# Edge ranking by masks and running sums, and dense stretches in three pieces, in a four-layer graph network kernel

### What does this kernel compute?

```python
# edges (src, dst), edge_type in 0..39; N = 6250, E = 106250, D = 128
# layer 0: relations
S   = segment_sum(h[src], dst * 40 + type).reshape(N, 40, D)
agg = einsum('nrd,rdf->nf', S, relation_weights) + cnt @ rFeatures
h   = agg * deg_isqrt
x   = layernorm(x + relu(h + h @ loop_weight))
# layer 1: attention, 4 heads of 64
h     = (x @ W).reshape(N, 4, 64);  a_src, a_dst = scores of h
alpha = softmax over the edges of a target of leaky_relu(a_src[src] + a_dst[dst])
out   = relu(segment_sum(h[src] * alpha, dst) + bias)
x     = layernorm(x + out @ fc_w + fc_b)
# layer 2: attention, 4 heads of 32
out = attention sum of proj[src] + x @ W_skip + bias
x   = layernorm(x + elu(out))
# layer 3: six routing rounds over the edges, then layernorm
```

### What was edited?

Ranking: the target tile of each edge is held as bf16; 49 tensor_scalar instructions write a byte mask for each tile; ScalarE sums 38 of the masks and VectorE the other 11; two matmuls give totals and first ranks. Then, for each tile, a running sum over the mask gives candidate ranks in PSUM and a predicated copy takes them where the mask is set. This is done first for the first 128 of 831 columns, and then for the rest. All is in one block with the scatters and the y table: the first 128 scatters wait only for the first 128 columns' rows; the y table starts after the second part, since its buffers share memory with the masks. The x and weight loads are issued on SyncE after the edges.

Dense stretches: the four phases (product, layer norm, table) between layers 0 and 1, and again between layers 1 and 2, become one block, `dense_layer`. Node tiles go in fours through TensorE without a staging copy (ScalarE moves the transposes out of PSUM, VectorE reads the products), and layer norm is done in three pieces (tiles 0-15, 16-31, 32-49), so that the next product works on one piece while another is normalised. The identity is added to the loop weight in place of adding h; the layer-1 bias and relu ride on ScalarE's move; the layer-2 bias is added to the skip part when it is read. GpSimd copies the scores. The loops are written out straight.

```diff
-            hot = sb("hot", [P, 2, RB, NT], bf16, tmp)
-            placed = sb("placed", [P, 2, RB, NT], fp32, tmp)
+            eq = wide[:].bitcast(u8)[:, 0:NT * EJP].rearrange("p (t j) -> p t j", t=NT)
...
-                        nc.tensor.matmul(pre, tri[:], hot[:, s], start=True, stop=False)
-                        for d in range(1, RB):
-                            nc.tensor.matmul(pre[:, d:RB, :], ones[:], hot[:, s, 0:RB - d, :],
-                                             start=False, stop=d == RB - 1)
-                        for j in range(RB):
-                            last = nc.tensor.matmul(ps[:, 2 * s + 1, 0:NT], ones[:], hot[:, s, j, :],
-                                                    start=j == 0, stop=j == RB - 1)
...
+                    for t in range(NT):
+                        v.tensor_scalar(eq[:, t, :], tile_b[:], float(t), None, ALU.is_equal).then_inc(s_hot, 1)
+                    dve.wait_ge(s_hot, NT)
+                    v.tensor_reduce(cnt[:, NA:NT], eq[:, NA:NT, :], AX.X, ALU.add).then_inc(s_cnt, 1)
...
+                    def scan(t, a, b, out):
+                        v.tensor_tensor_scan(out, one.broadcast_to([P, b - a]), eq[:, t, a:b], base[:, t:t + 1],
+                                             ALU.mult, ALU.add).then_inc(s_scan, 1)
+                    def take(t, a, b, data, done):
...
+                        v.copy_predicated(rank[:, a:b], eq[:, t, a:b], data).then_inc(s_cp, 1)
...
+                    for t in range(NA):
+                        act.wait_ge(s_hot, t + 1)
+                        if t:
+                            act.wait_ge(s_cnt_a, t)
+                        nc.scalar.activation(junk[:], eq[:, t, :], ACT.Copy, accum_out=cnt[:, t:t + 1])\
+                          .then_inc(s_cnt_a, 1)
...
                     for j in range(EJ):
+                        if j == 0:
+                            pool.wait_ge(s_row, 1)
+                        if j == CUT:
+                            pool.wait_ge(s_row, 2)
                         nc.gpsimd.indirect_dma_start(
...
-        def attention_tables(name, ph, f, w_in, s_in, d_in, skip_in, t_tab, a_src, a_dst, skip, split):
+        PIECES = ((0, 16), (16, 32), (32, NTP))
+        FOURS = [(a, min(a + 4, NTP)) for a in range(0, NTP, 4)]
...
+                    for g in range(4):
+                        add(g)
+                    centre(0)
+                    for g in range(4, 8):
+                        add(g)
+                    variance(0)
+                    centre(1)
+                    scale(0)
+                    for g in range(8, NG):
+                        add(g)
+                    variance(1)
+                    centre(2)
+                    scale(1)
+                    read(0)
+                    variance(2)
+                    read(1)
+                    scale(2)
+                    for g in range(2, NG):
+                        read(g)
...
-                attention_tables("t1", ph, F1, w1, att_s.rearrange("h f -> (h f)"), att_d.rearrange("h f -> (h f)"),
-                                 None, t1_tab, a_src, a_dst, None, True)
+                dense_layer("d1", ph, True, 1, F1, loopw, None, None, w1, att_s.rearrange("h f -> (h f)"),
+                            att_d.rearrange("h f -> (h f)"), None, None, t1_tab, a_src, a_dst, None)
```

More of the change, by code:

```diff
@@ L148, in gnn_resnorm_kernel @@
         with Phase() as ph:
+            CUT = 128
+            CARRY = 512 // CUT
+            NA = 38
+            XG = -(-NTP // 4)
+            GRP = R * D // 512
+            WRAP = 2
+            UN = 4
+            GROUPS = NTP * GRP // UN
+            YS = 3
             row_i = sb("row_i", [P, EJP], i32, ph)
@@ new lines, in gnn_resnorm_kernel @@
+            nch_f = sb("nch_f", [P, NT], fp32, ph)
+            nch_i = sb("nch_i", [P, NT], i32, ph)
+            ends = sb("ends", [P, NT], fp32, ph)
+            end_col = sb("end_col", [NT, 1], fp32, ph)
+            chunk_no = sb("chunk_no", [NT, NCH], fp32, ph)
+            past = sb("past", [NT, NCH], fp32, ph)
+            npr_f = sb("npr_f", [P, NT], fp32, ph)
+            npr_i = sb("npr_i", [P, NT], i32, ph)
+            pair_ends = sb("pair_ends", [P, NT], fp32, ph)
+            odd = sb("odd", [P, NT], fp32, ph)
@@ L522, in _ @@
                 @block.tensor
                 def _(pe):
+                    pe.wait_ge(s_id, 1)
+                    pe.wait_ge(s_cnt, 1)
+                    pe.wait_ge(s_cnt_a, NA)
+                    nc.tensor.matmul(ps[:, 6, 0:NT], onesf[:], cnt[:], start=True, stop=True)
+                    nc.tensor.matmul(ps[:, 6, 64:64 + NT], tri[:], cnt[:], start=True, stop=True).then_inc(s_tot, 1)
+                    pe.wait_ge(s_id, 2)
+                    pe.wait_ge(s_x, 32)
+                    pe.wait_ge(s_base, 1)
@@ new lines, in _ @@
+                    for m in range(XG):
+                        a, b = 4 * m, min(4 * m + 4, NTP)
+                        if m >= 2:
+                            pe.wait_ge(s_xt, m - 1)
+                        for t in range(a, b):
+                            last = nc.tensor.transpose(ps[:, 6 + m % 2, (t - a) * P:(t - a + 1) * P],
+                                                       x_sb[:, t, :], ident[:])
+                        last.then_inc(s_xtp, 1)
+                    pe.wait_ge(s_xt, XG)
@@ new lines, in _ @@
+                    pe.wait_ge(s_ec, 1)
+                    nc.tensor.matmul(ps[0:NT, 6, 0:1], ends[0:1, :], onesf[0:1, 0:1], start=True, stop=True)\
+                      .then_inc(s_ec, 1)
+                    pe.wait_ge(s_past, 1)
+                    for c in range(2):
+                        nc.tensor.matmul(ps[0:1, 4 + c, 0:NCH // 2], onesf[0:NT, 0:1],
+                                         past[:, c * NCH // 2:(c + 1) * NCH // 2], start=True, stop=True)\
+                          .then_inc(s_tile, 1)
@@ new lines, in _ @@
+                    pe.wait_ge(s_pe, 1)
+                    nc.tensor.matmul(ps[0:NT, 6, 2:3], pair_ends[0:1, :], onesf[0:1, 0:1], start=True, stop=True)
+                    nc.tensor.matmul(ps[0:NT, 6, 3:4], odd[0:1, :], onesf[0:1, 0:1], start=True, stop=True)\
+                      .then_inc(s_pc, 1)
+                    pe.wait_ge(s_pp, 1)
+                    nc.tensor.matmul(ps[0:1, 7, 0:NPAIR], onesf[0:NT, 0:1], pair_past[:, 0:NPAIR],
+                                     start=True, stop=True)
@@ L524, in _ @@
+                    nc.tensor.matmul(ps[:, 0, 0:NPAIR + 1], odd_rows[:], pair_past[:], start=True, stop=True)\
+                      .then_inc(s_pt, 1)
+                    pe.wait_ge(s_free, 1)
                     pe.wait_ge(s_w, 48)
@@ L946, in attention_tables @@
             wide = hf + 2 * HEADS + (D if skip_in is not None else 0)
-            wts = sb(f"wts_{name}", [P, 1, wide], fp32, ph)
-            att = sb(f"att_{name}", [P, 2, hf], fp32, ph)
-            prod = sb(f"attw_{name}", [P, 2, hf], fp32, ph)
-            rows = sb(f"rows_{name}", [P, 2, hf + HEADS], fp32, ph)
-            if split:
+            NG = len(FOURS)
+            RS = 3
+            turn_a, made_a, turn_b = ((0, 1), (2, 3), (4, 5)) if first else ((0, 1, 2, 3), (4, 5), (6, 7))
@@ new lines, in dense_layer @@
+            made_b = (6, 7, 0, 1, 2, 3) if first else (0, 1, 2, 3, 4, 5)
+            feats = acc[:, :, 0:k * D]
+            st_a = sb(f"stationary_a_{name}", [P, 2, k, 4 * P], fp32, ph)
+            st_b = sb(f"stationary_b_{name}", [P, 2, 4 * P], fp32, ph)
+            fc = sb(f"fc_{name}", [P, k, D], fp32, ph)
+            wts = sb(f"wts_{name}", [P, wide], fp32, ph)
+            att = sb(f"att_{name}", [P, 2, hf], fp32, ph)
+            attw = sb(f"attw_{name}", [P, 2, hf], fp32, ph)
+            rows = sb(f"rows_{name}", [P, RS, 4, hf + 2 * HEADS], fp32, ph)
@@ new lines, in dense_layer @@
+            s_ma = sem(f"products_made_{name}", ph)
+            s_c = sem(f"products_added_{name}", ph)
+            s_cen = sem(f"centred_{name}", ph)
+            s_sq = sem(f"squared_{name}", ph)
+            s_var = sem(f"variances_{name}", ph)
+            s_std = sem(f"deviations_{name}", ph)
+            s_nrm = sem(f"normalized_{name}", ph)
+            s_tb = sem(f"x_turned_{name}", ph)
+            s_sb = sem(f"x_stationary_{name}", ph)
+            s_mb = sem(f"rows_made_{name}", ph)
@@ L964, in attention_tables @@
+            s_rows = sem(f"rows_ready_{name}", ph)
+            s_as = sem(f"scores_copied_{name}", ph)
+            s_all = sem(f"score_parts_ready_{name}", ph)
+            s_ps = sem(f"score_parts_stored_{name}", ph)
+            s_st = [sem(f"rows_stored_{name}_{n}", ph) for n in range(RS)]
+            tab = t_tab.rearrange("(t p) w -> p t w", p=P)
             with nc.Block() as block:
@@ L966, in _ @@
                 def _(sp):
-                    sp.dma_start(wts[:, 0, 0:hf], w_in).then_inc(s_w, 16)
+                    sp.dma_start(fc[:], fc_in.rearrange("(k d) n -> d k n", d=P)).then_inc(s_fc, 16)
```

(156 more changed lines are left out.)

787 lines of the change are left out of this document (294 added, 493 removed).

### What does the profiler show before the change?

The page is one execution under the profiler, slowest core; times in us unless marked ns, Lnnn a source line. Parts: engine busy times, 40 slices in busy tenths (PEclk is TensorE's granted clock), DMA queues, the critical chain, the costliest instruction groups (busy, mean ns, idle before and its releaser), DMA issues. The chain is left out here.

```text
span 9611.4 us, 141354 instructions
## 1 busy us (share of the span) xinstructions
PE 5966.9 (62%) x38390; PEld 4786.4 (50%) x38390; DVE 6015.2 (63%) x15731; ACT 2266.4 (24%) x3453; POOL 6548.7 (68%) x5637
## 2 busy tenths in 40 slices
PE   4595002333338888688533434266656989899896
PEld 3342002333323333267433333255556989899896
DVE  6763004555556766565744444655557989899898
ACT  0000000000010000044221211222224556556564
POOL 0277776777717777577277776377776878788785
PEclk7997555555565555599866666666788999999998
DMA  0284004555539999989233333244446767666674
GB/s 26 91 307 175 2 2 95 126 126 126 123 60 206 210 208 208 181 278 289 81 81 77 79 77 62 80 128 130 129 129 156 221 190 220 192 211 202 192 221 145
DMA packets 1123862, 1403.93 MB, mean 146 GB/s; under 512 B 277754, under 2 KB 949326, under 8 KB 1109966
## 3 DMA queue, kind: packets, MB, share of 16 engines
q1 hardware_dynamic: 968178, 1095.75, 38.0%
q0 software_dynamic: 153312, 296.65, 16.0%
q10 hardware_dynamic: 1660, 3.20, 0.1%
HBM read 1011.06 MB, written 383.96 MB: 145 GB/s over the span
## 5 line engine op out<-in xcount | busy, mean ns | idle before, releaser
L517 POOL DMA_INDIRECT rec_tab<-pay,row_i x831 | 795.8, 958 | 674.2 <-ACTq L498 396.6
L2400 PE MATMUL ps<-u,wide_r 128*128 x9280 | 1142.5, 277 | 127.3 <-issue 88.9
L2231 POOL TENSOR_TENSOR msg_r<-zo_r,share_r 128x1024 f32<-128x1024 f32 x580 | 1122.0, 1935 | 103.2 <-DVE share_r L2290 47.9
L1531 POOL DMA_INDIRECT ring_e<-t_tab,src_row x880 | 875.3, 995 | 464.0 <-issue 267.9
L2400 PEld LDWEIGHTS ps<-u,wide_r 128*128 128x128 f32 x9280 | 1094.2, 194 | 129.2 <-issue 129.2
L2412 PE MATMUL ps<-msg_r,hots_r 128*128 128x128 f32 x9280 | 1141.2, 276 | 25.0 <-POOL msg_r L2231 23.5
L1973 POOL DMA_INDIRECT z_r<-x_tab,src_row x880 | 855.4, 972 | 425.9 <-issue 267.9
L2412 PEld LDWEIGHTS ps<-msg_r,hots_r 128*128 128x128 f32 x9280 | 1081.8, 192 | 35.4 <-POOL msg_r L2231 34.4
L597 POOL DMA_INDIRECT ring<-y_tab,y_row x880 | 884.3, 1005 | 306.4 <-issue 268.0
L1084 POOL DMA_INDIRECT ring_m<-t_tab,src_row x880 | 859.4, 977 | 306.7 <-issue 285.4
L2239 POOL TENSOR_TENSOR prod_r<-prod_r 128x512 f32<-128x512 f32 x580 | 734.3, 1266 | 322.2 <-DVE prod_r L2262 308.2
(11 more groups left out here) (316 smaller groups left out, 11319.7 us busy)
## 6 DMA issues: line engine op xcount, KB each, us to landing
zo_r<-zo_tab SPq DMA_DIRECT2D x2320, 192.0 KB, 2.8
ring_e<-k_tab SPq DMA_DIRECT2D x464, 260.0 KB
k_tab<-ring_m SPq DMA_DIRECT2D x220, 520.0 KB, 7.6
y_tab<-y_out SPq DMA_DIRECT2D x100, 1024.0 KB, 3.9
zo_tab<-z_r SPq DMA_DIRECT2D x110, 512.0 KB, 3.6
hot_bytes_e<-hb_tab SPq DMA_DIRECT2D x464, 64.0 KB, 3.2
dl_b<-dl_tab SPq DMA_DIRECT2D x220, 128.0 KB, 3.7
zo_tab<-hot_bytes SPq DMA_DIRECT2D x220, 128.0 KB
```

Of the source, the lines that this page charges most:

```text
L517: nc.gpsimd.indirect_dma_start(out=rec_tab, out_offset=bass.IndirectOffsetOnAxis(ap=row_i[:, j:j + 1], axis=0), in_=pay[:, j, :], in_offse ...
L1531: nc.gpsimd.indirect_dma_start(out=ring[:, b % ZR, c, :], out_offset=None, in_=t_tab, in_offset=bass.IndirectOffsetOnAxis(ap=src_row[:, b ...
L2231: nc.gpsimd.tensor_tensor(msg[:, g % WR].rearrange("p c (k d) -> p c k d", d=CD), z_of(g).rearrange("p c (k d) -> p c k d", d=CD), share[: ...
L2400: last = nc.tensor.matmul(ps[:, 2 * (g % 2) + c // 4, c % 4 * D:(c % 4 + 1) * D], wide[:, g % WR, c, :], u[:, bass.ds(tiles[g % NO % 4 * O ...
```

### How long did it take before?

| what | value |
| --- | --- |
| time, median of three | 9605.47 us |
| the profiled execution: its own time, its span | 9613.2 us, 9611.4 us |
| busy: PE, DVE, ACT, POOL | 5966.9, 6015.2, 2266.4, 6548.7 us |
| scatters (L517), busy on POOL | 831 calls, 795.8 us, mean 958 ns |
| gathers of layer 0 (L597), busy on POOL | 880 calls, 884.3 us, mean 1005 ns |
| POOL idle before the first scatter | 396.6 us |
| dense stretch between layers 0 and 1 | from about 2680 us to about 2845 us |
| dense stretch between layers 1 and 2 | from about 4635 us to beyond 4820 us |
| DMA share in 480 to 620 us (scatters beside y) | 0.80, 309 GB/s |
| DMA share in 620 to 2115 us | 0.36, 101 GB/s |

### What happened to the run time?

The edit saved 4.8% of the run time.

The changed kernel takes 9148.22 us (9146.13 to 9149.86, four runs) against 9605.61 us before: ratio 0.9524, interval 0.9507 to 0.954. That is 457.4 us less, against 440 forecast. The profiled execution's span is 9148.1 us.

A forecast was written before the change was run, and what follows sets the result against it. Ranking, then GpSimd's scatters, were taken to bound the kernel up to the first gather, TensorE's sum the overlapped dense stretches. Savings of 300 + 75 + 75 + 7 = 457 us, taken as 440, gave 9165 us, range 9115 to 9235.

The forecast's parts named there:

- First scatter near 95 to 100 us: Ranking before the scatters: totals near 60 us, then 49 scans and 49 predicated copies of 128 columns, 29 us, and row arithmetic.
- The other columns need 83 us, so the queue doesn't starve: Ranking of the other 703 columns: 49 times about 1.7 us, less than the 165 us that 128 scatters take.
- near 190: Start of the y table beside the scatters: forecast near 190 us, still ending before the scatters.
- With 1.292 us kept: Scatters on GpSimd: spacing stays 1.292 us, so the last scatter starts near 1170 us.
- 300 us saved: Ranking and scatters up to the first gather: earlier last scatter, near 1170 us, saves 300 us.
- Overlapped, TensorE's own sum bounds them: Dense stretches: layers 0 to 1 about 80 us against 155, layers 1 to 2 about 120 against 195; 75 us saved each.
- The four terms of the 109 us: TensorE between layers 1 and 2: products 35 us, transposes 20, 50 table tiles 39, transposes 15.
- 7 us more: Layer-2 bias pass: a further saving of 7 us.
- Of which I take 440: Whole kernel: of 457 us summed savings, 440 taken, allowing for fill and straight code that has to be fetched.
- The way to slower: Scans, copies and y stores stretch scatter spacing from 1.29 to 1.9 us: 500 us more, about 9670 us; slower 0.02.

### Why was the prediction right in its total, and where it was wrong?

The main cause of the gain is the head start of the scatters, the 831 indirect DMAs by which the edges are sorted. GpSimd issues them at one per 1.29 to 1.30 us, and the first starts at 102.5 us in place of 400.2. With the new ranking alone the kernel took 9364.5 us against 9665.1, 300.6 us less. The second cause is the new code of the two dense stretches: with it alone the kernel took 9501.3 us, 163.7 us less. The two sum to 464.3 us, and the whole change saved 465.1 us in another session in which the kernel before took the same to within 1 us (9664.5 to 9199.4): the parts add up.

**"First scatter near 95 to 100 us": 102.5, the mechanism held.** Totals were forecast at 60 us and came at 65. ScalarE's sum over a mask was put at 0.9 us from a 512-column move. The sum itself took 0.896 us, but each is followed by a 0.186 us instruction that reads the accumulator, and the pitch is 1.08 us. The running sums of 128 columns with their predicated copies (a copy that takes only the masked elements) took 31.2 us against 29, and the row arithmetic behind them 3 us more.

**"The other columns need 83 us, so the queue doesn't starve": it took 118 us, and it didn't starve.** A running sum with its predicated copy was put at 1.7 us for each of the 49 tiles and took 2.4: over 704 columns the sum alone takes 1.67 us, the copy 0.92, partly beside it. Between the two sizes, 576 columns cost 1.190 us (1.668 less 0.478), 2.07 ns a column, while a predicated copy costs about 0.63 us for them (0.92 less 0.29), 1.09 ns a column. The Trainium skill, DVE: opcode table, instruction layouts, handler registers and perf-mode slots, section 6 (Datapath and trigger behaviour), says that the built-in tensor_tensor_scan program runs at half throughput; the trace agrees, 2.07 against 1.09 ns a column. The rows were ready at 227 us, 40 us before the 128th scatter was through (102.5 plus 128 times 1.30 is 269), so the wrong size cost the scatters nothing. The y table, which waits for these columns too, started at 240 us and not near 190; its last product started at 671 us, 511 us before the last scatter.

**"With 1.292 us kept": nearly.** The spacing became 1.300 us, 7 us in all. It is not the ranking beside the scatters: holding the first scatter back until the whole ranking was done left the spread at 1079.0 us. With the ranking alone changed the spread was 1070.5 us and a scatter took 958 ns. With only the later dense code changed it was 1080.1 us and 969 ns, though that code runs long after the scatters; 831 times 11 ns is 9 us. What in the program makes those 11 ns is open.

**"300 us saved" at the start: 290.8 us.** Of the head start of 297.7 us, 125.4 us is the first 128 columns' going ahead: with that taken away the kernel took 9324.9 us, 125.5 us more than the changed kernel took in the other session (9199.4). About 45 us is that VectorE waits for the targets alone, which are loaded first (it begins at 20.6 us and not at 65.6 us), and the other 127 us or so the masks and running sums, which take 206 us for all columns where the one-hot batches took 335 us. The last two shares are read from the traces and were not tried singly.

**"Overlapped, TensorE's own sum bounds them": wrong, with the right total.** The forecast was 75 and 75 us saved, and 74.3 and 82.9 were. But the stretch between layers 1 and 2 was said to be bounded by 109 us of TensorE work and to take about 120 us; it took 108.4. TensorE was busy for 71.0 us of 106, VectorE for 81.9 us. (The other stretch was forecast at 80 us against 155. From gather to gather it took 122.9 against 197.2, but about 25 us at its start, the last chunks of layer 0, and 13 us at its end, before the next block begins, are in it before and after alike.) The four terms of the 109 us were 35 us of products, 20 of transposes, 39 of table products and 15 of their transposes; they took 28.5, 15.1, 26.6 and 7.8 us. They had been read from the old loops, where TensorE waits for VectorE between one tile and the next. There a table product averaged 437 ns from 4780 to 4820 us, where the full clock was granted; in the kernel without overlap of the phases it took 386 ns at the full clock, with no wait before it. At the mean of the whole stretch it went from 461 to 411 ns, while the mean granted clock went from 0.75 to 0.85; what share of that the clock has was not separated.

And the overlap hardly matters: with product, norm and table put one after the other, in the same block with the same pieces, the kernel took 9212.5 us against 9199.4, and the two stretches 134.7 and 118.1 us against 127.5 and 109.0. The old dense code took 202.3 and 193.8 us (with the new ranking, in the other session). So 143.3 of the 159.6 us were there without any overlap of the phases. The comparison crosses sessions, in which the new dense code took 126.5 to 128.1 and 108.0 to 109.0 us, so that moves it by about 2 us. Nine tenths of this gain therefore come from what the fused block does otherwise: VectorE's busy time fell from 107.5 us in 319 instructions to 67.7 in 96, and from 141.9 us in 315 to 81.9 in 143. In the second stretch it no longer moves the transposed tiles (20.7 and 14.2 us), leaves the bias and relu passes of 13.5 and 6.8 us to ScalarE and the copies of the scores (7.5 us) to GpSimd, and adds four tiles at a time (0.68 us for 512 columns against four of 0.29, 8.4 us in place of 14.6). Its waits for a row store to leave its buffer fell from 20.9 to 0.7 us in the first stretch. How the nine tenths split among these was not tried.

**Why overlap brings so little.** VectorE does the norm and takes both products' results as well, so its work can't be laid beside itself. Interleaved with norm steps, the first stretch's products took 33.2 us from first to last start where they took 17.5 us uninterrupted. Also ScalarE's order holds the table back: it squares the last piece before it moves the first tiles for the table. So the first table product starts at 4342.5 us, though a first piece is normalised by 4323 us; TensorE waits 9.6 us there. What another order would give was not tried. That the three pieces let the table run beside the norm is worth 3 to 5 us a stretch (131.5 and 113.1 us without it).

**The layer-2 bias, "7 us more": 9.5 us** from the last gather of layer 2 to the first of layer 3, with the 6.8 us pass gone and 2.5 us less of waiting for its loads before it.

**"Of which I take 440" was a discount of 17 us that nothing took.** The undiscounted sum of 457 us is the 457.4 measured, but partly by luck: the scatters fell 9 us short of their term and the dense stretches were 7 us over theirs, and the bias 2.5 us over. A fetching of the straight code is seen in no wait of VectorE inside the dense stretches; the 13 us that it waits at the start of the block behind the first of them are the same before and after.

**The way to slower** (scatters stretched from 1.29 to 1.9 us by the work beside them) did not come: beside the running sums they came at one per 1.27 us (98 in 124.5 us), beside the 300 GB/s of y stores at one per 1.30 (341 in 444 us), and after both at one per 1.30 (394 in 511 us).

### What carries over to other kernels?

When one engine issues a fixed queue of small DMAs at its own pace, the start of that queue is worth as much as anything beside it: cut the work before it so that the first part can go, and only check that the rest is ready in time. Before crediting overlap, ask which engine has the most work in the stretch and whether both sides of the overlap need it; a variant in the same block with the phases put one after the other tells in one run. Durations read from a loop that waits were longer here than in one that didn't, so a sum of them over-priced the engine.

### What did the runs show of the hardware?

- A ScalarE copy with an accumulated sum over 832 columns took 0.896 us and then 0.186 us for a separate instruction that reads the accumulator: 38 of them took 41 us.
- The running sum cost 2.07 ns a column (1.668 us at 704 columns, 0.478 at 128), the predicated copy 1.09.
- A scatter took 958 ns (median) in the two programs with the old dense code and 969 ns in the five with the new one, which runs over a thousand microseconds later. No run here tells why.
- The gathers of layer 1, whose chunks are also stored to memory, spread over 1160 to 1164 us in the first session and 1196 to 1207 us in the experiments' sessions, with the spreads of the other gathers within 3 us of before. No run tells what differs.
